# Graph layers with split fp32 products: adj tiles in a ring of four single tiles, mov_hi and mov_lo in rings of four

## What was changed

The ring of adj has four single tiles, each loaded by its own transfer of 512 KB, which waits for the one tile that it overwrites. ScalarE waits for every adj tile in place of every second. The rings of mov_hi and mov_lo have four tiles. The places of the loads in SyncE's list follow the new ring, and the first pair of adj_t of graph 0 has the key 0 in place of 1.

```diff
-RING_HI, RING_LO, RING_EW, ADJ_PAIRS = 3, 3, 3, 3
+RING_HI, RING_LO, RING_EW, RING_ADJ = 4, 4, 3, 4
...
-        adj_sb = sb("adj_sb", [P, 2 * ADJ_PAIRS, N])
+        adj_sb = sb("adj_sb", [P, RING_ADJ, N])
...
-        adj_in = by_set("adj_in", ADJ_PAIRS)
+        adj_in = by_set("adj_in", RING_ADJ)
...
-        def adj_pair(s):
-
-            return sum_item(s) // 2
-
         def adj_tile(s):
-            return adj_sb[:, 2 * (adj_pair(s) % ADJ_PAIRS) + s % 2, :]
+            return adj_sb[:, sum_item(s) % RING_ADJ, :]
...
                 loads.append((plan.at["E_bn", g] - 16, 0, "x", g, 0))
+                for j in range(NT):
+                    k = NT * plan.sums.index((0, g)) + j
+                    old = k - RING_ADJ
+                    free = -99 if old < 0 else NT * plan.pos[plan.sums[old // NT]] + old % NT + 1
+                    loads.append((max(free, NT * plan.pos[0, g] + j - 16), 1, "adj", g, j))
                 for j in range(NT // 2):
-                    k = NT // 2 * plan.sums.index((0, g)) + j
-                    free = -99 if k < ADJ_PAIRS else \
-                        NT * plan.pos[plan.sums[(k - ADJ_PAIRS) // (NT // 2)]] + 2 * ((k - ADJ_PAIRS) % (NT // 2)) + 2
-                    loads.append((max(free, NT * plan.pos[0, g] + 2 * j - 16), 1, "adj", g, j))
                     free = -99 if g < 2 else NT * plan.pos[3, g - 2] + 2 * j
-                    ready = (1, 1, 7, 11)[j] if g == 0 else NT * plan.pos[1, g] + 2 * j - (10 if g == 1 else 24)
+                    ready = (0, 1, 7, 11)[j] if g == 0 else NT * plan.pos[1, g] + 2 * j - (10 if g == 1 else 24)
                     loads.append((max(free, ready), 2, "adjt", g, j))
...
                 if what == "adj":
-                    k = NT // 2 * plan.sums.index((0, g)) + j
-                    if k >= ADJ_PAIRS:
-                        sp.wait_ge(lo_dve, 2 * (k - ADJ_PAIRS) + 2)
-                    ring = k % ADJ_PAIRS
-                    sp.dma_start(adj_sb[:, 2 * ring:2 * ring + 2, :], rows(adj, g)[:, 2 * j:2 * j + 2, :])\
-                        .then_inc(adj_in[ring], 16)
+                    k = NT * plan.sums.index((0, g)) + j
+                    if k >= RING_ADJ:
+                        old = k - RING_ADJ
+                        sp.wait_ge(lo_dve, lows(NT * plan.pos[plan.sums[old // NT]] + old % NT, True) + 1)
+                    ring = k % RING_ADJ
+                    sp.dma_start(adj_sb[:, ring, :], rows(adj, g)[:, j, :]).then_inc(adj_in[ring], 16)
...
                 if not is_cos(s):
-                    if s % 2 == 0:
-                        act.wait_ge(adj_in[adj_pair(s) % ADJ_PAIRS], 16 * (adj_pair(s) // ADJ_PAIRS + 1))
+                    act.wait_ge(adj_in[sum_item(s) % RING_ADJ], 16 * (sum_item(s) // RING_ADJ + 1))
```

## The computation

```python
h = relu(layernorm(x))
s = einsum('bid,bij->bjd', h, adj) / adj.sum(-1)[:, :, None]    # the sum, f = 0
x = x + relu(concat([h, s]) @ W.T + b)
h = relu(layernorm(x))
for i in range(3):                                             # convolutions, f = 1, 2, 3
    h = h @ W_i + b_i
    nh = h / norm(h)
    h = (adj * (nh @ nh.T)) @ h                                # relu after the last
x = x + h
```

## The kernel as it stood

| what | value |
|---|---|
| time, median of 3 runs | 812.39 us (811.15 to 815.7) |
| the profiled execution's own time | 812.34 us |
| span of the profiled execution | 810.5 us |
| TensorE (PE) matmul busy | 754.6 us, 93% |
| VectorE, ScalarE, GpSimd busy | 561.7, 510.0, 578.7 us |
| chain that ended last | PE 71%, DVE 12%, ACT 10%, issue 5% |
| adj_sb transfers | 32 of 1024 KB, median 5.2 us from issue to landing |
| adjt_sb transfers | 32 of 1024 KB, median 4.9 us from issue to landing |

### Profiler output for the unedited kernel

One profiled execution on the slowest core, in us unless ns is written; L12 is line 12 of the kernel. 1 busy time (PEld: TensorE's weight loads), 2 busy tenths in 40 slices (PEclk: granted clock), 3 DMA queues, 4 the chain that ended last, 5 costly groups with the idle time before them and its releaser, 6 DMA issues.

```text
span 810.5 us, 11770 instructions
## 1 busy us (share of the span) xinstructions
PE 754.6 (93%) x3712; PEld 616.7 (76%) x3712; DVE 561.7 (69%) x1284; ACT 510.0 (63%) x1273; POOL 578.7 (71%) x452
## 2 busy tenths in 40 slices
PE   4958779999899999999899999999989999999997
PEld 3746668887688788888687788888778878888885
DVE  5756556778878666586968766676887856666654
ACT  6743546576785666577777555567677656565562
POOL 1206378893847789897464879988383888989986
PEclk9978999999999999999999999999999999999999
DMA  9980200004553360002643433000453320000001
GB/s 341 337 313 17 115 0 1 1 2 155 164 175 104 105 234 1 1 1 55 216 146 130 157 111 122 1 1 1 159 205 131 107 102 27 0 1 2 1 1 52
DMA packets 34254, 76.91 MB, mean 95 GB/s; under 512 B 1296, under 2 KB 17680, under 8 KB 34192
## 3 DMA queue, kind: packets, MB, share of 16 engines
q1 hardware_dynamic: 34192, 76.16, 27.1%
HBM read 71.96 MB, written 4.19 MB: 94 GB/s over the span
## 4 chain that ended last, share of the span: by engine, by line
PE 71%; DVE 12%; ACT 10%; issue 5%; POOL 1%; DMA 1%; ACTq 0%; DVEq 0%; POOLq 0%
PE gram L374 27%; PE ysum L396 22%; PE ysum L405 11%; PE stage L421 8%; PE stage L423 4%; DVE ew L479 2%; ACT mov_hi L642 2%; ACT squares L726 2%; ACT val L660 2%; DVE mov_lo L488 2%; ACT h_sb L660 1%; DVE x_sb L543 1%; DVE pair L512 1%; ACT yt L693 1%; DVE val L589 1%
## 5 line engine op out<-in xcount | busy, mean ns | idle before, releaser
L764 POOL TENSOR_TENSOR mov_lo<-ew,mov_hi 128x512 fp32r<-128x512 f32 x384 | 489.7, 1309 | 176.5 <-ACT mov_hi L642 161.0
L479 DVE SCALAR_TENSOR_TENSOR ew<-gram,rnorm,adjt_sb 128x512 f32<-128x512 f32 x384 | 267.6, 743 | 121.5 <-PE gram L374 105.6
L642 ACT ACTIVATE mov_hi<-ew 128x512 fp32r<-128x512 f32 x384 | 225.1, 629 | 186.3 <-DVE ew L479 117.7
L396 PE MATMUL ysum<-mov_hi,sta_hi 128*128 128x512 f32 x512 | 173.6, 410 | 12.1 <-POOL sta_lo L776 6.5
L396 PE MATMUL ysum<-mov_hi,sta_lo 128*128 128x512 f32 x512 | 164.4, 392 | 0.0
L405 PE MATMUL ysum<-mov_lo,sta_hi 128*128 128x512 f32 x512 | 160.5, 395 | 3.8 <-DVE mov_lo L488 2.5
L374 PE MATMUL gram<-ht_lo,ht_hi 128*128 128x512 f32 x384 | 127.2, 392 | 0.0
L374 PE MATMUL gram<-ht_hi,ht_lo 128*128 128x512 f32 x384 | 124.3, 395 | 2.2 <-DVE ew L479 1.7
L374 PE MATMUL gram<-ht_hi 128*128 128x512 f32 x384 | 123.4, 393 | 0.0
L405 PEld LDWEIGHTS ysum<-mov_lo,sta_hi 128*128 128x128 f32 x512 | 95.3, 188 | 32.7 <-DVE mov_lo L488 6.9
L396 PEld LDWEIGHTS ysum<-mov_hi,sta_hi 128*128 128x128 f32 x512 | 90.7, 189 | 36.4 <-issue 22.3
(11 more groups left out here) (43 smaller groups left out, 636.0 us busy)
## 6 DMA issues: line engine op xcount, KB each, us to landing
adj_sb<-in_adj SPq DMA_DIRECT2D x32, 1024.0 KB, 5.2
adjt_sb<-in_adj_t SPq DMA_DIRECT2D x32, 1024.0 KB, 4.9
x_sb<-in_x SPq DMA_DIRECT2D x8, 512.0 KB, 6.3
out<-x_sb SPq DMA_DIRECT2D x8, 512.0 KB, 3.2
cst<-in_consts SPq DMA_DIRECT2D x1, 640.0 KB, 5.0
```

Source lines behind the costliest of these rows:

```text
L396: mm = nc.tensor.matmul(ysum[:, part], sta[:, q * P:(q + 1) * P], mov_hi[:, s % RING_HI, part], start=(q == 0 and sta is hi), stop=False)
L479: nc.vector.scalar_tensor_tensor(out=ew[:, c % RING_EW, cols], in0=gram[:, c % 2, cols], scalar=rnorm[plan.cos_index[f, g] % 4][:, q:q + 1 ...
L642: nc.scalar.activation(mov_hi[:, s % RING_HI, cols], ew[:, c % RING_EW, cols], ACT.Copy)\
L764: nc.gpsimd.tensor_tensor(mov_lo[:, s % RING_LO, cols], ew[:, c % RING_EW, cols], mov_hi[:, s % RING_HI, cols].bitcast(F32), ALU.subtract)\
```

## On the chip

Change in run time: +1.8%.

The changed kernel takes 828.23 us (median; 823.32 to 828.37), the kernel before took 812.11 us beside it: a ratio of 1.018, 95% interval 1.0137 to 1.0222. The forecast was 813.9 us with a range of 807.5 to 821.

What follows compares the result with a forecast made beforehand. The prediction took TensorE as the limit where the deeper rings act. From 812.4 us, minus 1.5 (mov rings), plus 2.5 (opening), plus 0.5 (later sums) gave 813.9 us, range 807.5 to 821.

Steps and rivals of the forecast that it cites:

- Later sums: plus 0.5 us: Six later sums: adj refills leave about three 1.4 us slots before use, transfer perhaps 3.5 us; few short stalls, plus 0.5 us.
- Deeper mov rings: minus 1.5 us: From 135 us on: fourth mov_hi and mov_lo tiles shorten TensorE's few mov_lo waits (2.4 us), not yt's; minus 1.5 us.
- Opening: plus 2.5 us: Two opening sums: less prefetch, 1 MB adj_t pair (3.2 us) before sixth adj tile; finer refills win some back; plus 2.5 us.
- Strongest way to the other side: 808 us: Eight sums: fourth mov tiles absorb VectorE's side work, opening no later; 808 us; chance 0.21 of over 0.5% faster.

## Afterwards

### Why the prediction was wrong: the later sums were sized by a margin of slots

The main cause of the measured outcome is the depth of the adj ring: with six single adj tiles, and mov rings of three, the kernel took 812.6 us (ratio to before 1.0014), with four and the same mov rings 825.4 us. By the traces 10.7 us of the difference are late refills of adj tiles in three of the later sums. The rest lies in the opening, where the kernel with six tiles also had one more adj_t pair ahead of the first refill, which is worth about half of the opening's loss. The prediction saw that the ring pays, and nearly sized the opening; it failed on the later sums.

1. *Later sums: plus 0.5 us.* This is the step that failed. It held that the load of an adj tile leaves after mov_lo of four tiles back, about three slots of 1.4 us ahead of its use, and takes perhaps 3.5 us, "nearly exact, so a few short stalls", alike in six sums. Measured: 10.65 us in the sums of graphs 3, 5 and 7 (3.68, 3.57, 3.40 us), and 0.09 us in those of graphs 2, 4 and 6 together. The length of the transfer was right where nothing ran beside it: 512 KB took 3.3 us. In the sum of graph 2 the margin held too: the last three tiles came 0.50, 0.98 and 1.05 us late for ScalarE and cost the phase nothing. In the sums of graphs 3, 5 and 7 it did not hold, for two things stand in the way of the refill there. In the sum of graph 3, its tiles numbered 0 to 7, VectorE's residual add of the graph whose third convolution has just ended, 2.15 us, lies between mov_lo of tile 2 and mov_lo of tile 3, so that tile 7 cannot be asked for until 244.42 us. And SyncE issues in one order: the store of out stands ahead of the refills of tiles 6 and 7 and waits for that same add, so that tile 6, whose place was free at 241.19 us, left at 243.80 us. With the store moved behind the refills the kernel took 822.9 us and these three sums lost 5.7 us; with the store's transfer moved but its wait left in place it took 829.1 us and they lost 11.0 us. So about half of the term was SyncE standing still. The other half remains with any order of SyncE's list; by the trace it is tile 7 behind the add, and a kernel with the add moved, which would show it, was not run. A ring of six is free of both: before, the last pair needed only mov_lo of tile 1 and was issued at 235.02 us, some 5 us ahead of the store.

2. *Deeper mov rings: minus 1.5 us.* Wrong in sign. With both mov rings at three the kernel took 825.4 us, with both at four 828.2 us: plus 2.8 us by the medians (the intervals of the two ratios overlap), 1.7 us in the trace, in the three convolutions ahead of these sums, which lost 0.37, 0.66 and 0.68 us with four and nothing with three. That TensorE hardly ever waits for mov_lo (2.4 us in all) should have capped the gain near zero; the price was not looked for. It is the fourth mov_lo tile: with mov_lo alone at three the time was 825.4 us again. GpSimd no longer pauses for TensorE ahead of the sums of graphs 3, 5 and 7, its mov_lo falls on VectorE's small operation that makes nbias, and that takes 0.77 us in place of 0.17 us, on the way to ScalarE's normalisation. These 0.60 us are near to the 0.66 and 0.68 us of two of the places and more than the 0.37 us of the first; that they are the cause is read from the traces, and no run changed that operation alone. The same term held that no ring moves TensorE's wait for yt, 4.3 us from 135 us on; it became 8.1 us.

3. *Opening: plus 2.5 us.* Right in kind and near in size: 3.2 us. It priced the 1 MB pair of adj_t in front of the sixth adj tile at 3.2 us, less what finer refills win back. With that pair issued ahead of the first refill the kernel took 826.2 us, 2.0 us less, and the second of the opening's sums ended 1.53 us late where it had ended 3.05 us late. So the transfer was worth about 1.5 us (a rough size: kernels that left these loads alone ended that sum 2.7 to 4.6 us late) and the shallow ring the other half, which the prediction gave no term; that the sum came near is in part luck. Finer refills ended the first sum 0.27 us earlier, and that was gone by the end of the second.

4. *Strongest way to the other side: 808 us.* It rested on bubbles of TensorE that deeper mov rings would absorb. The waits for mov_lo grew from 2.4 to 2.9 us; nothing was absorbed.

5. *Singles in place of pairs.* No term was given to it, and none was needed: six single tiles in place of three pairs changed the time by 0.14%, with an interval that reaches down to -0.03%.

The range failed mainly with the first point: 807.5 to 821 us left 7 us above the forecast, and the later sums were 10 us off and the mov rings 3 to 4 us.

The Trainium skill, DMA: Bandwidth & Descriptors, section on the anatomy of one DMA, gives a time of about 2.0 us plus the bytes at 436 GB/s for a transfer issued by GpSimd, by estimate 3.2 us for 512 KB. These transfers are issued by SyncE, and the trace comes to the same at best: 3.2 us was the shortest landing of an adj tile in the changed kernel, 4.6 us the median.

### What to carry to other kernels

A ring's margin is not the number of slots times the mean slot. Walk one period for each refill: which instruction frees the place, what stands ahead of that instruction on its own engine, and what stands ahead of the refill in the issuing engine's list. An issuing engine that waits ahead of one transfer holds back all that follow (829.1 us with the wait ahead of the refills, 822.9 us with it behind them), so a store whose data come late belongs behind the loads whose places are already free. And a deeper ring behind an engine that nobody waits for has little gain to give, but can take away a pause in which another engine did something small and urgent (828.2 us with four mov_lo tiles, 825.4 us with three).

### What the runs showed of the hardware that was not expected

VectorE's operation on 128x8 elements with two operands in SBUF took 0.17 us with GpSimd idle and 0.77 us beside GpSimd's fp32 subtraction. The mov_lo of VectorE, mostly 1.22 us, took 1.77 us (in the kernel before) and 2.18 us (in the changed one) where GpSimd was at work. It looks like a wait for the end of the GpSimd instruction that is running, and not like a slower pace:

| VectorE's instruction | usual time, us | beside GpSimd, us | longer by, us | GpSimd's instruction still ran for, us |
|---|---|---|---|---|
| nbias, 128x8, from 227.16 us, changed kernel | 0.17 | 0.77 | 0.60 | 0.74 (to 227.90 us) |
| mov_lo, from 230.04 us, kernel before | 1.22 | 1.77 | 0.55 | 0.69 (to 230.73 us) |
| mov_lo, from 233.34 us, changed kernel | 1.22 | 2.18 | 0.96 | 1.09 (to 234.43 us) |

In all three the delay is 0.13 to 0.14 us less than what was left of GpSimd's instruction. The Trainium skill, SBUF — State Buffer, section "Who interferes with whom", says that a VectorE instruction with two inputs in SBUF contends with a GpSimd instruction that reads SBUF; its section "Summary: rules for kernel authors" says that the one issued second is blocked until the first has finished. These traces agree in size; no run here measured the two instructions by themselves.
